# Gated cross-attention block: the fourth block's maxima ahead of a hidden tile's low part, the next group's statistics earlier

## The chip, the cores and the metric

The kernel runs on one core of one Trainium2 chip. The metric is device time in microseconds (us). The engines are named as in the profile: PE is TensorE (PEld its weight loads), DVE is VectorE, ACT is ScalarE, POOL is GpSimd, SP is SyncE, whose queue issues all the DMAs here.

## The reference

A transformer block on 32 sequences of 128 tokens with 256 features, in float32. Cut to what matters:

```python
x = x + tanh(g_xattn) * attention(ctx, ctx, layernorm(x), mask)   # 16 heads of depth 16
h = bitlinear(n, w_fc) + gate * (n @ v.T @ fast_b.T @ u.T)        # n = layernorm(x), 1024 hidden
r = maximum(h, 0)
x = x + tanh(g_ffn) * bitlinear(r * r, w_proj)
```

`layernorm` subtracts the mean over the 256 features and divides by the root of the variance plus 1e-5; `bitlinear` multiplies by weights rounded to -1, 0, 1 and a scale.

## The kernel before

The 32 sequences are worked in 8 **groups** of 4 sequences (b = 0 to 3), 512 tokens each. The work of a group is cut into named steps, and a table written by hand, `period`, sets their order. An entry is (distance, name, arguments): in the period of group g, the step is done for group g + distance. So one period holds attention steps of group g (distance 0), feed-forward steps of groups g-1 and g-2, and loads, statistics and projections of groups g+1 and g+2. A period has four lists, `block0` to `block3`, one for each sequence b. Every engine walks the same table (`walk`) and takes from it only the steps that it has a function for, in this order; the engines meet only at semaphores. Each engine does its instructions in order, so one that waits holds up all behind it. Groups 3 to 5 run in a loop; the others are unrolled. The period of group 0 has no feed-forward steps (distance below 0), that of group 6 has none of distance 2, that of group 7 none of distance 1 or 2; a tail follows.

The steps that the text speaks of:

- `S1` (PE, line 609): scores of one sequence in a first pass, 16 heads into the four banks of `bank_score`. `Max` (DVE, line 965) takes the row maxima of the scores, in two halves, (b, 0) and (b, 1). `Shift` (PE, line 618) turns them, `MaxRow` (ACT, line 793) copies them out, `ShiftLoad` (SP, line 464) puts them by 4 DMAs as one more row into `q_stack`, and `S2` (PE, line 631) makes the scores again with the maxima subtracted. `Exp` (ACT), `Mix` (PE, line 647), `Evict` (ACT) follow. `S2` of sequence b also waits until both halves of `Max` of sequence b+1 are taken.
- `Turn4` (PE, line 654) turns the mix of a sequence, `Norm4` (DVE, lines 972 and 975) divides by the sum and writes `attn`, `Turn2` (PE, line 660) turns `attn` back, `AttnHigh` (ACT, line 812) and `AttnLow` (DVE, line 980) split it into two parts, `Out` (PE, line 534) projects it, `OutSum` (DVE, lines 987 and 990) adds the residual and counts the statistics of the second norm.
- For each of the 8 hidden tiles u of the feed-forward part: `Up` (PE, lines 708 and 711), `Relu` (ACT, lines 840 and 845, which also writes the square's high part `sq_hi`), `Square` (POOL, line 1079), `SqLow` (DVE, line 1022, the square minus its high part). `SqLow` u waits for `Square` u; `Square` u waits for `Relu` u and for `SqLow` u-2; `Relu` u waits for `Square` u-2. `Down` multiplies the tiles by the second weights.
- For the first norm of a coming group: `XLoad` (SP, line 448) loads `x_in`, `XStats` (DVE, lines 930 to 936) makes mean and variance of its 4 sequences, `XRstd` (POOL, lines 1048 and 1051) adds epsilon and raises to the power -0.5, `XNorm` (DVE, line 942) normalises.
- `XVal` (PE, line 534, into `bank_x`) projects the values of the next group, `StackQ` and `StackK` (SP, lines 471 and 485) spread queries and keys of the next group over partitions by 8 and 9 DMAs.

Of the kernel before, what the change touches and what calls it, by code (L numbers as in the profile page):

```python
# [57 lines left out]
def period(before, after):  # L58

    block0 = [
        (-2, "Keep", 1),
        (0, "S1", 0),
        (-1, "Turn4", 2),
        (0, "Max", 0, 0), (-1, "Norm4", 2),
        (-2, "Up", 7), (-2, "Relu", 7), (-2, "Square", 7),  # L70
        (-1, "Turn3", 0), (-1, "NtHigh", 0),
        (-1, "Turn2", 2), (-1, "AttnHigh", 2), (0, "Max", 0, 1), (-1, "AttnLow", 2),
        (0, "XVal", 2), (-2, "SqLow", 6),
        (-1, "S2", 3), (-1, "Exp", 3, 0), (-1, "Exp", 3, 1), (0, "ValSum", 2), (-1, "NtLow", 0),
        (-1, "Out", 2), (-1, "OutSum", 2), (-2, "SqLow", 7),
        (1, "XTurn", 0),
        (0, "Shift", 0), (0, "MaxRow", 0), (0, "ShiftLoad", 0), (1, "XTHigh", 0), (1, "XTLow", 0),
        (-2, "Down", 0),
        (-1, "Mix", 3, 0), (-1, "Mix", 3, 1), (-1, "Evict", 3), (-2, "Gain", 0), (-2, "Sum", 0),
        (1, "XTurn", 1), (1, "XTHigh", 1), (1, "XTLow", 1), (0, "ResBias", 0),  # L80
        (-2, "Down", 1), (-2, "Gain", 1), (-2, "Sum", 1),
        (0, "StackQ", 1), (0, "StackK", 1), (-2, "Store", 0), (2, "XLoad"),
    ]
    block1 = [
        (0, "S1", 1),
        (-1, "Turn4", 3),
        (0, "Max", 1, 0), (-1, "Norm4", 3),
        (-2, "Down", 2), (0, "Max", 1, 1),
        (-1, "Turn2", 3), (-1, "AttnHigh", 3), (-1, "AttnLow", 3),
        (0, "XVal", 3), (1, "CtxHigh"), (0, "ValSum", 3), (-2, "Gain", 2), (-2, "Sum", 2), (1, "CtxLow"),  # L90
        (0, "S2", 0), (0, "Exp", 0, 0), (0, "Exp", 0, 1),
        (-1, "Out", 3), (-1, "OutSum", 3), (-1, "Stats2", 1), (-1, "Rstd2", 1),
        (1, "XProj", 0), (1, "Bias", 0),
        (0, "Shift", 1), (0, "MaxRow", 1), (0, "ShiftLoad", 1), (0, "Load", 1),
        (-2, "Down", 3), (-1, "Norm2", 1),
        (0, "Mix", 0, 0), (0, "Mix", 0, 1), (0, "Evict", 0), (-2, "Gain", 3), (-2, "Sum", 3), (-2, "Store", 1),
        (1, "XProj", 1), (1, "Bias", 1), (2, "CLoad"),
    ]
    block2 = [
        (0, "ResBias", 1), (-1, "Keep", 0),  # L100
        (0, "S1", 2),
        (0, "Turn4", 0),
        (0, "Max", 2, 0), (0, "Norm4", 0),
        (-1, "Turn3", 1), (-1, "NtHigh", 1), (-1, "NtLow", 1),
        (1, "XProj", 2), (1, "Bias", 2),
        (0, "Turn2", 0), (0, "AttnHigh", 0), (0, "Max", 2, 1),
        (-1, "LowRank"), (-1, "LowHigh"), (0, "AttnLow", 0), (-1, "LowLow"),
        (0, "S2", 1), (0, "Exp", 1, 0), (0, "Exp", 1, 1), (1, "StackQ", 0),
        (0, "Out", 0), (0, "OutSum", 0),
        (-1, "Up", 0),  # L110
        (0, "Shift", 2), (0, "MaxRow", 2), (0, "ShiftLoad", 2), (-1, "Relu", 0), (-1, "Square", 0),
        (1, "XProj", 3), (1, "Bias", 3), (1, "StackK", 0), (-1, "SqLow", 0),
        (0, "Mix", 1, 0), (0, "Mix", 1, 1), (0, "Evict", 1), (2, "XStats"), (2, "XRstd"),
        (-1, "Up", 1), (-1, "Relu", 1), (-1, "Square", 1),
    ]
    block3 = [
        (-1, "SqLow", 1),
        (0, "S1", 3),
        (0, "Turn4", 1),
        (0, "Max", 3, 0), (0, "Norm4", 1),  # L120
        (-1, "Up", 2), (-1, "Relu", 2), (-1, "Square", 2),
        (1, "XVal", 0),
        (0, "Turn2", 1), (0, "AttnHigh", 1), (0, "Max", 3, 1), (0, "AttnLow", 1),
        (-1, "Up", 3), (-1, "Relu", 3), (-1, "Square", 3), (-1, "SqLow", 2), (1, "ValSum", 0),
        (0, "S2", 2), (0, "Exp", 2, 0), (0, "Exp", 2, 1),
        (0, "Out", 1), (0, "OutSum", 1), (0, "Stats2", 0), (0, "Rstd2", 0), (-1, "SqLow", 3),
        (-1, "Up", 4),
        (0, "Shift", 3), (0, "MaxRow", 3), (0, "ShiftLoad", 3), (-1, "Relu", 4), (-1, "Square", 4), (1, "Load", 0),
        (2, "XNorm"),
        (-1, "Up", 5),  # L130
        (0, "Mix", 2, 0), (0, "Mix", 2, 1), (0, "Evict", 2), (-1, "Relu", 5), (-1, "Square", 5), (-1, "SqLow", 4),
        (0, "Norm2", 0),
        (-1, "Up", 6), (-1, "Relu", 6), (-1, "Square", 6), (-1, "SqLow", 5),
        (1, "XVal", 1), (1, "ValSum", 1),
    ]
    if not before:
        block0 += [(0, "Ternary", 0)]
        block1 += [(0, "OverHalf", 2), (0, "LowWeights", 0)]
        block2 += [(0, "OverHalf", 3), (0, "LowWeights", 1), (0, "Ternary", 1)]
        block3 += [(0, "LowWeights", 2)]  # L140
    return [step for block in (block0, block1, block2, block3) for step in block if -before <= step[0] <= after]
# [71 lines left out]
def walk(engine, stages):  # L213

    def run(g, steps):
        for distance, name, *arg in steps:
            if name in stages:
                stages[name](g + distance, *arg)

    run(0, stages_before())  # L220
    run(0, period(0, 2))
    run(1, period(1, 2))
    run(2, period(2, 2))
    with engine.Fori(3, GROUPS - 2) as g:
        run(g, period(2, 2))
    run(GROUPS - 2, period(2, 1))
    run(GROUPS - 1, period(2, 0))
    run(GROUPS - 1, tail())
# [913 lines left out]
```

## Time and profile before

| | |
|---|---|
| median of 3 runs | 520.35 us (518.19 to 521.26) |
| profiled execution | 519.18 us, span 517.4 us |
| PE busy | 441.6 us (85%) |
| DVE busy | 302.4 us (58%) |
| ACT busy | 253.7 us (49%) |
| POOL busy | 184.9 us (36%) |
| chain that ended last | PE 52%, issue 20%, DVE 11%, POOL 8%, ACT 4% |
| PE waiting for `attn` (line 660 for line 975) | 23.7 us in 14 waits, the longest 3.8 us |
| DVE `SqLow` (line 1022) waiting for `Square` | 51.0 us in 31 waits |

A busy PE is matmuls in flight, not the array at its peak. The shares of the chain say on which engine the work lay that ended last, followed back from the end; "issue" in it is time in which the engine waited for nothing that the profile shows. The granted clock of PE is given as a share of 2.4 GHz, so 0.50 is 1.2 GHz. The profiled execution took 1.8 us more than its span.

### The profile page before, as it was taken

What the parts mean: (1) busy time and instruction counts of PE and PEld (TensorE: products, weight loads), DVE (VectorE), ACT (ScalarE), POOL (GpSimd) and SP (SyncE); (2) the same over time, 40 slices, a digit from 0 to 9 for tenths busy, and PEclk for the clock granted to TensorE, in tenths of its full rate; (3) what the DMA queues carried; (4) which work ended last, traced back from release to release, by engine and by line L of the source; (5) the groups of instructions that cost most, each with busy time, mean ns of one, the idle gap of its engine ahead of it and who ended that gap; (6) DMA issues with size and microseconds to landing.
All of it is one profiled execution on the core that took longest, in us unless ns stands there. A gap on an engine that the chain in (4) does not pass through costs nothing.

```text
span 517.4 us, 13127 instructions
## 1 busy us (share of the span) xinstructions
PE 441.6 (85%) x4968; PEld 362.2 (70%) x4968; DVE 302.4 (58%) x621; ACT 253.7 (49%) x409; POOL 184.9 (36%) x205
## 2 busy tenths in 40 slices
PE   1687188667989998899899989999899999979986
PEld 0366066555767976798688868887688778857885
DVE  4065756664677545855586555655775466555544
ACT  2450033235565365735573556446653674368624
POOL 5101423412153423433342434333444143236444
PEclk9995569779999998999999997999899999999999
DMA  6810013101410241015101510042102210210001
GB/s 209 280 31 13 1 43 120 49 2 43 124 24 23 63 140 30 23 34 156 36 29 30 155 37 26 15 114 77 23 27 60 60 36 22 58 44 2 22 22 41
DMA packets 32430, 30.31 MB, mean 59 GB/s; under 512 B 6368, under 2 KB 29944, under 8 KB 32384
## 3 DMA queue, kind: packets, MB, share of 16 engines
q1 hardware_dynamic: 32384, 29.69, 20.2%
q8 instruction: 30, 0.49, 0.4%
q14 instruction: 16, 0.13, 0.1%
HBM read 16.80 MB, written 4.21 MB: 41 GB/s over the span
## 4 chain that ended last, share of the span: by engine, by line
PE 52%; issue 20%; DVE 11%; POOL 8%; ACT 4%; SPq 2%; DMA 1%; POOLq 0%; DVEq 0%; ACTq 0%
PE bank_x L534 7%; PE bank_f L708 7%; PE bank_score L631 6%; PE bank_f L735 4%; PE bank_mix L647 4%; PE bank_mix L534 4%; PE bank_f L736 4%; POOL square L1079 4%; PE bank_score L609 4%; DVE maxima L965 4%; ACT relu L840 2%; PE bank_f L711 2%; PE bank_mix L654 2%; PE bank_x L566 1%; PE bank_mix L660 1%
## 5 line engine op out<-in xcount | busy, mean ns | idle before, releaser
L1079 POOL TENSOR_TENSOR square<-relu 128x512 f32<-128x512 f32 (+1 forms) x72 | 72.6, 1009 | 90.1 <-ACT relu L840 87.9
L965 DVE TENSOR_REDUCE maxima<-bank_score 128x8 f32<-128x1024 f32 x64 | 77.8, 1218 | 32.8 <-PE bank_score L609 32.8
L1022 DVE TENSOR_TENSOR sq_lo<-square,sq_hi 128x512 fp32r<-128x512 f32 (+1 forms) x72 | 48.5, 678 | 51.1 <-POOL square L1079 51.0
L799 ACT ACTIVATE probs<-bank_score 128x1024 f32<-128x1024 f32 x64 | 62.0, 1022 | 21.9 <-PE bank_score L631 21.5
L840 ACT ACTIVATE relu<-bank_f,fc_scale 128x512 f32<-128x512 f32 (+1 forms) x72 | 45.4, 631 | 36.2 <-PE bank_f L711 36.1
L1085 POOL TENSOR_TENSOR kept<-y,kept 128x256 f32<-128x256 f32 x32 | 23.7, 741 | 89.7 <-DVE y L1028 89.6
L735 PE MATMUL bank_f<-pj_tern,sq_hi 128*128 128x256 f32 x200 | 50.6, 291 | 0.0
L736 PE MATMUL bank_f<-pj_tern,sq_lo 128*128 128x256 f32 x200 | 48.6, 281 | 0.0
L708 PE MATMUL bank_f<-nt_hi,fc_tern 128*128 128x512 f32 (+1 forms) x144 | 47.6, 413 | 0.0
L631 PE MATMUL bank_score<-q_stack,k_stack 18*128 18x128 f32 x1024 | 41.1, 301 | 3.4 <-DVE maxima L965 1.8
L631 PEld LDWEIGHTS bank_score<-q_stack,k_stack 18*128 18x128 f32 x1024 | 34.9, 203 | 12.6 <-issue 8.7
L845 ACT ACTIVATE sq_hi<-relu 128x512 fp32r<-128x512 f32 (+1 forms) x72 | 42.0, 584 | 2.3
L708 PE MATMUL bank_f<-nt_lo,fc_tern 128*128 128x512 f32 (+1 forms) x144 | 42.7, 378 | 0.0
L609 PE MATMUL bank_score<-k_stack,q_stack 17*128 17x128 f32 x1024 | 39.4, 292 | 2.0 <-issue 2.0
L1063 POOL TENSOR_TENSOR res<-res,bias_o 128x256 f32<-128x256 f32 x32 | 23.9, 769 | 46.0 <-DMA res<-in_x 46.0
L609 PEld LDWEIGHTS bank_score<-k_stack,q_stack 17*128 17x128 f32 x1024 | 33.1, 194 | 10.2 <-issue 8.5
L807 ACT ACTIVATE mix_t<-bank_mix 128x512 f32<-128x512 f32 x32 | 19.2, 598 | 40.8 <-PE bank_mix L647 40.6
L647 PE MATMUL bank_mix<-probs,vals 128*32 128x128 f32 x1024 | 36.0, 283 | 3.2 <-ACT max_rows L793 3.2
L735 PEld LDWEIGHTS bank_f<-pj_tern,sq_hi 128*128 128x128 f32 x200 | 37.8, 189 | 1.2 <-issue 0.7
L736 PEld LDWEIGHTS bank_f<-pj_tern,sq_lo 128*128 128x128 f32 x200 | 37.8, 189 | 0.0
L812 ACT ACTIVATE at_hi<-bank_mix 128x256 fp32r<-128x256 f32 x32 | 12.2, 380 | 52.0 <-PE bank_mix L660 51.9
L786 ACT ACTIVATE qk<-bank_x,bias_qk 128x512 f32<-128x512 f32 x32 | 21.9, 686 | 30.9 <-PE bank_x L534 30.9
(132 smaller groups left out, 896.0 us busy)
## 6 DMA issues: line engine op xcount, KB each, us to landing
x_in<-in_x SPq DMA_DIRECT2D x8, 512.0 KB, 3.9
c_in<-in_ctx_t SPq DMA_DIRECT2D x8, 512.0 KB, 4.7
res<-in_x SPq DMA_DIRECT2D x16, 256.0 KB, 2.8
q_stack<-qk SPq DMA_DIRECT2D x128, 32.0 KB, 2.0
k_stack<-qk SPq DMA_DIRECT2D x128, 32.0 KB
out_x<-kept SPq DMA_DIRECT2D x16, 256.0 KB, 3.0
q_stack<-max_rows SPq DMA_DIRECT2D x128, 2.0 KB
fc_in<-in_w_fc_t SPq DMA_DIRECT2D x1, 1024.0 KB, 8.1
```

Of the source, the lines that this page charges most:

```text
L534: mm = pe.matmul(dst, lhs, rhs, start=n == 0, stop=n == len(pairs) - 1)
L609: mm = pe.matmul(bank_score[:, r, j * SEQ:(j + 1) * SEQ], q_stack[rows, j, toks], k_stack[rows, j, toks], start=True, stop=True)
L631: mm = pe.matmul(bank_score[:, r, j * SEQ:(j + 1) * SEQ], k_stack[rows, j, toks], q_stack[rows, j, toks], start=True, stop=True)
L647: mm = pe.matmul(bank_mix[STRIP * j:STRIP * (j + 1), quarter * SEQ:(quarter + 1) * SEQ], vals[:, b, h, :], probs[:, h, :], start=True, sto ...
L708: pe.matmul(dst, fc_tern[:, k, hid], t[:, k, cols], start=n == 0, stop=False)
L735: pe.matmul(dst, sq_hi[:, u, toks], pj_tern[:, u, :], start=u == 0, stop=False)
L736: mm = pe.matmul(dst, sq_lo[:, u, toks], pj_tern[:, u, :], start=False, stop=u == HC - 1)
L799: act.activation(probs[:, 8 * t:8 * (t + 1), :].rearrange("p h t -> p (h t)"), bank_score[:, 2 * t:2 * t + 2, :].rearrange("p r n -> p (r ...
L840: act.activation(relu[:, u % 2, cols], bank_f[:, u % 2, 0:cols.stop - cols.start], ACT.Relu, scale=fc_scale[:, u:u + 1]).then_inc(relu_mad ...
L965: dve.tensor_reduce(maxima[:, b, 0:HEADS].rearrange("p (j r) -> p r j", r=QUARTERS)[:, 2 * t:2 * t + 2, :], bank_score[:, 2 * t:2 * t + 2, ...
L1022: dve.tensor_tensor(sq_lo[:, u, cols], square[:, u % 2, cols], sq_hi[:, u, cols].bitcast(F32), ALU.subtract).then_inc(sq_lo_made, 1)
L1079: pool.tensor_tensor(square[:, u % 2, cols], relu[:, u % 2, cols], relu[:, u % 2, cols], ALU.mult).then_inc(square_made, 1)
```

## The change

`XStats` of group g+2 goes from behind `Evict` of sequence 1 to right behind `OutSum` of sequence 0 in `block2`; `XRstd` is written behind `Square` 0; and `SqLow` 1 leaves the head of `block3` and comes behind `AttnLow` of sequence 1, before `SqLow` 2. One line less in the table moves all later lines of the file up by one.

```diff
@@ block2
-        (0, "Out", 0), (0, "OutSum", 0),
+        (0, "Out", 0), (0, "OutSum", 0), (2, "XStats"),
         (-1, "Up", 0),
-        (0, "Shift", 2), (0, "MaxRow", 2), (0, "ShiftLoad", 2), (-1, "Relu", 0), (-1, "Square", 0),
+        (0, "Shift", 2), (0, "MaxRow", 2), (0, "ShiftLoad", 2), (-1, "Relu", 0), (-1, "Square", 0), (2, "XRstd"),
         (1, "XProj", 3), (1, "Bias", 3), (1, "StackK", 0), (-1, "SqLow", 0),
-        (0, "Mix", 1, 0), (0, "Mix", 1, 1), (0, "Evict", 1), (2, "XStats"), (2, "XRstd"),
+        (0, "Mix", 1, 0), (0, "Mix", 1, 1), (0, "Evict", 1),
         (-1, "Up", 1), (-1, "Relu", 1), (-1, "Square", 1),
     ]
     block3 = [
-        (-1, "SqLow", 1),
         (0, "S1", 3),
         (0, "Turn4", 1),
         (0, "Max", 3, 0), (0, "Norm4", 1),
         (-1, "Up", 2), (-1, "Relu", 2), (-1, "Square", 2),
         (1, "XVal", 0),
-        (0, "Turn2", 1), (0, "AttnHigh", 1), (0, "Max", 3, 1), (0, "AttnLow", 1),
+        (0, "Turn2", 1), (0, "AttnHigh", 1), (0, "Max", 3, 1), (0, "AttnLow", 1), (-1, "SqLow", 1),
```

On DVE, from the end of `OutSum` 0 in `block2` to the second `Max` of sequence 3 in `block3`, the order before was this (`x_and_norm` is the tile that holds `x1`):

```order
L987 TENSOR_TENSOR x_and_norm<-bank_mix,res 128x256
L990 BN_STATS n_stat<-x_and_norm 128x6
L1022 TENSOR_TENSOR sq_lo<-square,sq_hi 128x512
L930 BN_STATS x_stat<-x_in 128x6 x4
L934 MEMSET hold 128x1
L936 BN_AGGR x_mean<-x_stat 128x2 x4
L1022 TENSOR_TENSOR sq_lo<-square,sq_hi 128x512
L965 TENSOR_REDUCE maxima<-bank_score 128x2x4
L972 RECIPROCAL denom<-bank_mix 128x16
L975 TENSOR_TENSOR attn<-bank_mix,denom 128x256
L965 TENSOR_REDUCE maxima<-bank_score 128x2x4
```

And now, in the same place:

```order
L986 TENSOR_TENSOR x_and_norm<-bank_mix,res 128x256
L989 BN_STATS n_stat<-x_and_norm 128x6
L929 BN_STATS x_stat<-x_in 128x6 x4
L933 MEMSET hold 128x1
L935 BN_AGGR x_mean<-x_stat 128x2 x4
L1021 TENSOR_TENSOR sq_lo<-square,sq_hi 128x512
L964 TENSOR_REDUCE maxima<-bank_score 128x2x4
L971 RECIPROCAL denom<-bank_mix 128x16
L974 TENSOR_TENSOR attn<-bank_mix,denom 128x256
L964 TENSOR_REDUCE maxima<-bank_score 128x2x4
```

The four statistics and their aggregates stand before `SqLow` 0 instead of behind it, and the second `sq_lo` row, `SqLow` 1, is gone from ahead of the maxima.

Further on in the same block, DVE had this from `AttnLow` 1 on:

```order
L980 TENSOR_TENSOR at_lo<-bank_mix,at_hi 128x256
L1022 TENSOR_TENSOR sq_lo<-square,sq_hi 128x512
L957 TENSOR_TENSOR vals<-bank_x,bias_v 128x16x16
L987 TENSOR_TENSOR x_and_norm<-bank_mix,res 128x256
L990 BN_STATS n_stat<-x_and_norm 128x6
```

and has this now:

```order
L979 TENSOR_TENSOR at_lo<-bank_mix,at_hi 128x256
L1021 TENSOR_TENSOR sq_lo<-square,sq_hi 128x512 x2
L956 TENSOR_TENSOR vals<-bank_x,bias_v 128x16x16
L986 TENSOR_TENSOR x_and_norm<-bank_mix,res 128x256
L989 BN_STATS n_stat<-x_and_norm 128x6
```

`SqLow` 1 and `SqLow` 2 now stand together. The orders of PE, ACT, POOL and SP are the same before and after: between `Square` 0 and `Square` 1 POOL had `XRstd` already, and no DMA is moved.

## Rows read from the trace of the kernel before

**Rows 1.** Chain of waits, block 3 of group 3: start us, us, what.

```profile
247.26 1.05 POOL square L1079
...
248.94 1.40 DVE x_stat L930 x4
250.47 0.29 DVE x_mean L936 x3
...
252.19 1.05 POOL square L1079
...
253.87 1.22 DVE maxima L965
```

**Rows 2.** Timeline of PE: before each Turn2 of sequence 1, groups 2 to 7.

```profile
200.37 0.44 PE L660 MATMUL bank_mix<-ident,attn 128*128 128x128 f32 x2 [2.04 <-DVE attn L975]
...
255.77 0.44 PE L660 MATMUL bank_mix<-ident,attn 128*128 128x128 f32 x2 [2.31 <-DVE attn L975]
...
308.77 0.44 PE L660 MATMUL bank_mix<-ident,attn 128*128 128x128 f32 x2 [2.32 <-DVE attn L975]
...
364.88 0.69 PE L660 MATMUL bank_mix<-ident,attn 128*128 128x128 f32 x2 [2.31 <-DVE attn L975]
...
417.53 0.44 PE L660 MATMUL bank_mix<-ident,attn 128*128 128x128 f32 x2 [0.82 <-DVE attn L975]
...
465.84 0.44 PE L660 MATMUL bank_mix<-ident,attn 128*128 128x128 f32 x2 [1.53 <-DVE attn L975]
```

**Rows 3.** Timeline of DVE: block 2 and 3 of group 3, and one row of group 1.

```profile
156.82 1.58 DVE L1022 TENSOR_TENSOR sq_lo<-square,sq_hi 128x512 fp32r<-128x512 f32 x1 [0.93 <-POOL square L1079]
...
239.14 1.23 DVE L965 TENSOR_REDUCE maxima<-bank_score 128x8 f32<-128x1024 f32 x1 [3.00 <-PE bank_score L609]
...
245.52 0.43 DVE L990 BATCH_NORM_STATS2 n_stat<-x_and_norm 128x6 f32<-128x256 f32 x1
...
253.26 0.69 DVE L1022 TENSOR_TENSOR sq_lo<-square,sq_hi 128x512 fp32r<-128x512 f32 x1 [2.51 <-POOL square L1079]
...
259.41 0.42 DVE L987 TENSOR_TENSOR x_and_norm<-bank_mix,res 128x256 f32<-128x256 f32 x1 [1.30 <-PE bank_mix L534]
```

**Rows 4.** Timeline of PE: first-pass scores and S2 in groups 3 and 7.

```profile
237.81 1.17 PE L609 MATMUL bank_score<-k_stack,q_stack 17*128 17x128 f32 x32
...
249.82 1.17 PE L609 MATMUL bank_score<-k_stack,q_stack 17*128 17x128 f32 x32
...
257.29 1.17 PE L631 MATMUL bank_score<-q_stack,k_stack 18*128 18x128 f32 x32
...
461.39 1.17 PE L609 MATMUL bank_score<-k_stack,q_stack 17*128 17x128 f32 x32
```

**Rows 5.** Groups 1 to 5 behind Turn2: length, busy us of five engines, PE clock, DMA share, GB/s.

```profile
146.00:150.00 4.00, 2.79 (x40) 2.18 (x41) 3.51 (x7) 1.51 (x3) 0.69 (x2) 1.00 0.25 58
...
200.40:205.40 5.00, 5.00 (x46) 3.94 (x47) 2.32 (x4) 2.41 (x4) 1.04 (x1) 0.66 0.19 45
...
255.90:260.40 4.50, 4.50 (x51) 3.62 (x52) 3.12 (x8) 3.21 (x5) 1.04 (x1) 1.00 0.20 46
...
308.80:316.60 7.80, 7.80 (x52) 6.25 (x53) 4.59 (x12) 3.65 (x6) 1.97 (x3) 0.57 0.09 21
...
364.90:369.70 4.80, 4.80 (x46) 3.73 (x47) 2.41 (x4) 2.22 (x4) 1.04 (x1) 0.68 0.15 34
```

**Rows 6.** Timelines of SP's queue (groups 0, 3), PE (group 0) and POOL (group 3).

```profile
90.62 2.24 SPq L464 DMA_DIRECT2D q_stack<-max_rows  x4
...
93.97 1.28 PE L631 MATMUL bank_score<-q_stack,k_stack 18*128 18x128 f32 x32 [1.22 <-DMA q_stack<-max_rows]
...
235.23 0.42 SPq L448 DMA_DIRECT2D x_in<-in_x  x1
...
250.49 2.24 SPq L464 DMA_DIRECT2D q_stack<-max_rows  x4
...
253.55 1.30 POOL L1079 TENSOR_TENSOR square<-relu 128x512 f32<-128x512 f32 x1 [0.32 <-ACT relu L840]
```

## The prediction

> **What bounds the kernel now.** I read the page first: PE is busy for 85% of the span and holds most of the chain that ended last, so what counts is where PE stands still, and where its clock is low. The list of PE's waits then shows one name on top, the wait of `Turn2` (line 660) for `attn`. The timeline of PE places it: in groups 1 to 7 there is such a gap before the `Turn2` of sequence 1 in block 3, of 2.04, 2.04, 2.31, 2.32, 2.31, 0.82 and 1.53 us (the rows are those of groups 2 to 7; that of group 1 reads like that of group 2) [rows 2]. In the steady loop hardly another gap of PE is left.
>
> The chain of waits through group 3 tells what the gap is made of [rows 1]. POOL's `Square` 0 ends at 247.26 + 1.05 = 248.31. DVE does `SqLow` 0, and only then the statistics of the group after next, from 248.94 to 250.47 + 0.29 = 250.76. POOL's `XRstd` waits for them and stands in POOL's order ahead of `Square` 1, which so begins at 252.19, 1.43 us after the statistics. DVE's `SqLow` 1 has waited 2.51 us for it and begins at 253.26 [rows 3]. Behind it in DVE's order stands the first half of `Max` 3, at 253.87 [rows 1]. Its scores had been ready since 249.82 + 1.17 = 250.99 [rows 4]. `Norm4` follows, and `Turn2` comes 255.77 - 253.87 = 1.90 us after the start of `Max` [rows 1, 2]. PE had run out of other work at 255.77 - 2.31 = 253.46. So DVE, with 58% of busy time, holds PE up, by order and not by load.
>
> **The change, part by part.** No instruction is added or removed; PE, ACT, POOL and SP keep their orders. Only DVE's order changes, in two places.
>
> *`XStats` ahead of `SqLow` 0.* `OutSum` 0 ends at 245.52 + 0.43 = 245.95 [rows 3]. The statistics take 250.76 - 248.94 = 1.82 us [rows 1], so they end at about 247.8. `Square` 0 ends at 248.31, so they lie whole in time in which DVE waited, at no cost. POOL can do `XRstd` right behind `Square` 0; with at most the 1.43 us of now it is over by 249.8, and `Square` 1 can begin from then on, as soon as its `Relu` is done, instead of at 252.19. The cover is the wait of DVE for `Square` 0; were it gone, the 1.82 us would delay `SqLow` 0 to 250.1, which with its 0.69 us still ends before the scores at 250.99. The statistics also need `x_in`, whose load is issued at 235.23, over 10 us before [rows 6].
>
> *`SqLow` 1 behind `AttnLow` 1.* `Max` 3 no longer waits for `Square` 1. In another place DVE took up such scores 239.14 - (237.81 + 1.17) = 0.16 us after their end [rows 3, 4], so it starts at 250.99 + 0.16 = 251.15, and `Turn2` could start at 251.15 + 1.90 = 253.05. PE is free only at 253.46: **the gap is gone whole**, with 0.4 us to spare. In terms of `S1`'s start that is 1.17 + 0.16 + 1.90 = 3.23 us later, and PE's own work after it takes 253.46 - 249.82 = 3.64 us. Groups 1, 2, 4, 5 and 6 have the same work between `S1` and `Turn2`; I take their gaps whole too: 2.04 + 2.04 + 2.31 + 2.32 + 2.31 + 0.82 = 11.84 us. Group 6 has no statistics in it, only the second move. In group 7 `XVal` of a next group is missing, PE is free sooner, and `Turn2` can start at 461.39 + 3.23 = 464.62 instead of 465.84 [rows 2, 4]: 1.22 us of its 1.53. Together **13.1 us**.
>
> What the moved `SqLow` 1 costs in its new place: 0.6 to 0.7 us of DVE [rows 3], between `AttnLow` 1 and `OutSum` 1. There DVE had 1.30 us of idle time before it took `OutSum` [rows 3], which moves up with PE. So it is hidden, with 0.6 us left. `Square` 3 waits for it, but also for the `Relu` of an `Up` that comes behind `Turn2`, later still.
>
> What is late next. `S2` 2 moves from 257.29 [rows 4] up by 2.31 to 254.98. It needs both halves of `Max` 3: the second stands right behind the write of `attn`, so it starts no later than `Turn2` could, and ends by 253.05 + 1.22 = 254.27. It needs the max rows of `ShiftLoad` 2, which SP issues from 250.49 to 252.73, bound by the 8 DMAs ahead of them. In group 0, where `S2` did wait for them, it began 93.97 - (90.62 + 2.24) = 1.11 us after the last issue [rows 6]. By that they are there at 253.84, and 1.1 us are to spare. No other wait that I find is nearer, and from `S2` on every engine's work follows PE's at the same distance as now.
>
> *The clock.* Behind three of the seven gaps, in groups 2, 4 and 5, PE ran for a while at a granted clock of 0.66, 0.57 and 0.68, thus in part at 1.2 GHz; in groups 1 and 3 it stayed at 1.00 [rows 5]. PE is busy throughout the three stretches, so a stretch of length L at clock c loses L x (1 - c): 5.00 x 0.34 = 1.70, 7.80 x 0.43 = 3.35, 4.80 x 0.32 = 1.54, together **6.6 us**. That fits the distances of the `Turn2` rows [rows 2]: 53.0 us from group 3 to 4, with no drop, and 56.11 us from 4 to 5. Each fall followed a standstill of 2 us or more; the gaps of 0.82 and 1.53 us brought none. With the gaps gone I expect the falls to go too. The bounds are nothing and, if one fall not seen here were also avoided in most runs, some 3 us more; I take 6.6 as the row that bears on it directly. The Trainium skill, TensorE: Matmul & The Clock Gate, part 4 on transposes, says that transposes don't count as work for the clock gate as matmuls do; `Turn4` and `Turn2` are such. By that rule alone a full PE could still fall there, and the sum would be 13.1 us without the 6.6. The row of group 3, at 1.00 despite the gap and both transposes, speaks for weighing it low.
>
> Two-input work on DVE beside POOL can cost: one `SqLow` next to POOL's squares took 1.58 instead of 0.69 us [rows 3]. `Square` 2 keeps its start at 253.55 and, beside no `SqLow`, should take the 1.05 us of the first instead of 1.30 [rows 1, 6], so until 254.6. `AttnLow` stands ahead of `SqLow` 1 and behind the maxima that end by 254.27, and takes some 0.4 us, so `SqLow` 1 starts at about 254.7: they just miss each other. If they met, 0.9 us would go against the 0.6 left, 0.3 us for each of 7 groups, 2 us in all. The Trainium skill, GPSIMD Engine Reference, section 1, says that the two engines share their memory interfaces when DVE has two inputs; the 1.58 agrees, and the maxima and statistics with their one input would be free of it.
>
> **The sum.** 13.1 + 6.6 = 19.7 us. The profiled execution took 519.18 us (span 517.4 and 1.8 around it) and would take 499.5; it is 1.2 us below the median of the three runs, 520.35, from which the same sum gives **500.7 us**.
>
> **The rivals.**
>
> *The clock falls anyway.* The gaps vanish, but PE falls to 1.2 GHz about as often as now. For it: two of five gaps of 2 us or more brought no fall, so something beside the gap decides. Against it: every fall stands right behind a long gap, and none in the dense stretches. Time: 520.35 - 13.1 = 507.2 us. Chance 0.15. The transpose rule above would act in this way.
>
> *The gap moves to `S2`.* Max rows or the second maxima come late, and PE waits 0.5 to 1.5 us there in each of 7 groups: 3.5 to 10.5 us given back, so 504 to 511 us. Against it stand 1.1 us and 0.7 us to spare. Chance 0.08.
>
> *No gain.* DVE's order does not decide after all, and another input of `Norm4` or `Turn2` is late. The one other input, `Turn4` of sequence 1, follows `S1` by half a microsecond and is done before `Max` ends. Time 520. Chance 0.02.
>
> *Slower.* One mechanism: DMA of the max rows. `S2` 2 now asks for them 2.31 us sooner; if the 4 DMAs came more than 1.1 us later than in group 0's row, PE would wait, and if they came over 3.4 us later, the whole gap of 2.3 us would be back, with DVE's work also bunched behind it. The gap would then stand in all 7 groups at 2.3 us or above, and if a fall of the clock of 2.2 us (6.6 / 3) followed it in every one, that is 4 falls more: 520.35 + 8.8 = 529 us. It decides at `S2` of sequence 2. Nothing in the rows shows such landings. Chance 0.02.
>
> **How the numbers follow.** The forecast has the rest, 0.73, with its own range of 498 to 504 us (group 7's remainder, the contention of 2 us, a fall more or less of the clock). The range for 8 in 10 reaches to the clock rival and half of the second: 497 to 508.5 us. About 0.5%, 2.6 us, is what a measurement of this kernel can tell from no change. Only the last two rivals and a sliver of the second end there: faster 0.96, same 0.02, slower 0.02.
>
> **What would show it.** In the profile after: the `Turn2` rows of sequence 1 in groups 1 to 6 have no idle time before them, that of group 7 about 0.3 us; `Max` 3's first half starts 0.2 us after its scores; `XRstd` begins right behind `Square` 0; the starts of `Turn2` lie 50.7 us apart in the loop (53.0 - 2.3); the clock stands at 1.00 from the second period on; `OutSum` 1 still has idle time before it. I would be wrong if a wait of `S2` for `q_stack` or for the maxima appears, if `SqLow` 1 takes 1.5 us and `OutSum` 1 comes late, or if the clock falls within a stretch in which PE never stood still.

## The result

The changed kernel takes 499.54 us in the median of 4 runs (497.32 to 500.66), the kernel before 519.97 us beside it (518.19 to 521.26): a ratio of 0.9604, with a 95% interval of 0.9556 to 0.9652. It is **20.4 us faster**; 19.7 us were forecast, and a time of 500.7. The profiled execution took 500.66 us, its span is 498.9. A run over 1.5% above the fastest of the same kernel counts as slow; the medians below leave such runs out, which are two of the six of xstats_only and two of the four of max_plus3.

The page of the changed kernel, head, busy rows, clock digits and chain:

```profile
span 498.9 us, 13127 instructions
...
PE 438.3 (88%) x4968; PEld 361.4 (72%) x4968; DVE 302.8 (61%) x621; ACT 252.9 (51%) x409; POOL 189.4 (38%) x205
...
PEclk9995559758899999999999999999999999999999
...
PE 69%; issue 12%; DVE 9%; ACT 5%; POOL 1%; SPq 1%; DMA 1%; ACTq 0%; POOLq 0%; DVEq 0%
```

The same instructions are done; the chain that ended last now runs through PE for 69% instead of 52%, and through POOL for 1% instead of 8%. From the twelfth slice on, the clock digit is 9 throughout (90% or more).

The timeline of DVE in group 3, from the statistics of `OutSum` 0 on; it answers to [rows 3]:

```profile
241.52 0.43 DVE L989 BATCH_NORM_STATS2 n_stat<-x_and_norm 128x6 f32<-128x256 f32 x1
241.87 1.39 DVE L929 BATCH_NORM_STATS2 x_stat<-x_in 128x6 f32<-128x256 f32 x4
...
244.34 0.69 DVE L1021 TENSOR_TENSOR sq_lo<-square,sq_hi 128x512 fp32r<-128x512 f32 x1 [0.67 <-POOL square L1078]
247.08 1.23 DVE L964 TENSOR_REDUCE maxima<-bank_score 128x8 f32<-128x1024 f32 x1 [2.04 <-PE bank_score L608]
...
250.79 1.28 DVE L1021 TENSOR_TENSOR sq_lo<-square,sq_hi 128x512 fp32r<-128x512 f32 x2
...
252.90 0.42 DVE L986 TENSOR_TENSOR x_and_norm<-bank_mix,res 128x256 f32<-128x256 f32 x1 [0.49 <-PE bank_mix L533]
```

The statistics lie in what was idle time: DVE still waits 0.67 us for `Square` 0 after them. Before `Max` 3 it now waits 2.04 us for the scores, where the scores had waited for it. `SqLow` 1 and 2 take 1.28 us together, and 0.49 us of idle time is left ahead of `OutSum` 1.

The timeline of PE in the same place, to be held against [rows 2, 4]:

```profile
245.84 1.17 PE L608 MATMUL bank_score<-k_stack,q_stack 17*128 17x128 f32 x32
...
249.31 0.38 PE L659 MATMUL bank_mix<-ident,attn 128*128 128x128 f32 x2
...
299.81 0.38 PE L659 MATMUL bank_mix<-ident,attn 128*128 128x128 f32 x2
...
350.31 0.38 PE L659 MATMUL bank_mix<-ident,attn 128*128 128x128 f32 x2
...
447.33 0.44 PE L659 MATMUL bank_mix<-ident,attn 128*128 128x128 f32 x2 [0.23 <-DVE attn L974]
```

The `Turn2` rows of sequence 1 have no bracket any more, so no idle time before them, in groups 1 to 6; group 7 keeps 0.23 us. They stand 50.5 us apart in the loop; it was 53.0 without a fall of the clock and 56.1 with one, and 50.7 was forecast. Behind them the clock holds, in the windows of busy time and granted clock behind the `Turn2` of groups 3, 4 and 5 (columns as in [rows 5]):

```profile
249.30:254.00 4.70, 4.70 (x54) 3.82 (x53) 3.74 (x11) 4.03 (x7) 2.37 (x2) 1.00 0.19 43
299.80:304.50 4.70, 4.70 (x54) 3.82 (x53) 3.74 (x11) 4.17 (x7) 2.37 (x2) 1.00 0.22 51
350.30:355.00 4.70, 4.70 (x54) 3.82 (x53) 3.74 (x11) 4.17 (x7) 2.37 (x2) 1.00 0.23 51
```

**Where the time came from.** The first scores of sequence 3 in group 1 start at 141.54 before and at 145.07 now. Up to there only the first move has acted, and only on the order of DVE. From there to the end it is 517.4 - 141.54 = 375.9 us before and 498.9 - 145.07 = 353.8 now: 22.0 us in the changed part. The gaps give 2.04 + 2.04 + 2.31 + 2.32 + 2.31 + 0.82 + (1.53 - 0.23) = 13.1. The three falls give the 6.6 worked out in the prediction. A third part was not foreseen: two gaps of PE one block later, behind groups 1 and 2, are gone, 0.93 + 1.04 = 2.0 us. Together 21.7 of 22.0; 3.5 us were lost again in the first part. The kernel before had these rows, the first of them the gap of group 1 that counts into the 13.1:

```profile
147.21 0.44 PE L660 MATMUL bank_mix<-ident,attn 128*128 128x128 f32 x2 [2.04 <-DVE attn L975]
160.55 0.44 PE L660 MATMUL bank_mix<-ident,attn 128*128 128x128 f32 x2 [0.93 <-DVE attn L975]
...
215.34 0.44 PE L660 MATMUL bank_mix<-ident,attn 128*128 128x128 f32 x2 [1.04 <-DVE attn L975]
```

The busy time of PE over the same stretch tells the two causes apart in another way. The same 4068 matmuls kept it busy for 347.35 us before and 340.24 now, which is 7.1 us for the clock. Its idle time fell from 28.5 to 13.6 us, which is 14.9 for all gaps, against 13.1 + 2.0.

### The profile page after: what moved, and what is told of

Same layout as the page of the kernel before. It is cut to its first block, busy times and chain, and to the rows that moved or that the text cites. A ratio compares the mean times of both kernels' runs of the same rounds, so it can differ in the third digit from the quotient of the medians.

```text
span 498.9 us, 13127 instructions
## 1 busy us (share of the span) xinstructions
PE 438.3 (88%) x4968; PEld 361.4 (72%) x4968; DVE 302.8 (61%) x621; ACT 252.9 (51%) x409; POOL 189.4 (38%) x205
## 4 chain that ended last, share of the span: by engine, by line
PE 69%; issue 12%; DVE 9%; ACT 5%; POOL 1%; SPq 1%; DMA 1%; ACTq 0%; POOLq 0%; DVEq 0%
PE bank_x L533 11%; PE bank_f L707 11%; PE bank_score L608 7%; PE bank_mix L646 6%; PE bank_score L630 6%; PE bank_mix L533 5%; PE bank_f L734 5%; PE bank_f L735 5%; PE bank_mix L653 3%; PE bank_f L710 3%; ACT relu L839 2%; DVE maxima L964 2%; PE bank_f L533 2%; PE bank_x L565 2%; DVE x_in L941 1%
## 5 line engine op out<-in xcount | busy, mean ns | idle before, releaser
L1078 POOL TENSOR_TENSOR square<-relu 128x512 f32<-128x512 f32 (+1 forms) x72 | 75.3, 1047 | 85.0 <-ACT relu L839 82.4
L1021 DVE TENSOR_TENSOR sq_lo<-square,sq_hi 128x512 fp32r<-128x512 f32 (+1 forms) x72 | 46.0, 651 | 22.6 <-POOL square L1078 22.5
L707 PE MATMUL bank_f<-nt_hi,fc_tern 128*128 128x512 f32 (+1 forms) x144 | 46.1, 401 | 0.0
L608 PE MATMUL bank_score<-k_stack,q_stack 17*128 17x128 f32 x1024 | 40.9, 300 | 3.7 <-issue 3.7
L608 PEld LDWEIGHTS bank_score<-k_stack,q_stack 17*128 17x128 f32 x1024 | 34.5, 201 | 12.0 <-issue 10.3
L630 PE MATMUL bank_score<-q_stack,k_stack 18*128 18x128 f32 x1024 | 40.0, 295 | 3.0 <-DVE maxima L964 2.6
L630 PEld LDWEIGHTS bank_score<-q_stack,k_stack 18*128 18x128 f32 x1024 | 33.9, 197 | 11.4 <-issue 7.9
L707 PE MATMUL bank_f<-nt_lo,fc_tern 128*128 128x512 f32 (+1 forms) x144 | 41.4, 368 | 0.0
L646 PEld LDWEIGHTS bank_mix<-probs,vals 128*32 128x32 f32 x1024 | 26.8, 111 | 11.5 <-issue 9.0
```

The source lines that it names most:

```text
L608: mm = pe.matmul(bank_score[:, r, j * SEQ:(j + 1) * SEQ], q_stack[rows, j, toks], k_stack[rows, j, toks], start=True, stop=True)
L630: mm = pe.matmul(bank_score[:, r, j * SEQ:(j + 1) * SEQ], k_stack[rows, j, toks], q_stack[rows, j, toks], start=True, stop=True)
L646: mm = pe.matmul(bank_mix[STRIP * j:STRIP * (j + 1), quarter * SEQ:(quarter + 1) * SEQ], vals[:, b, h, :], probs[:, h, :], start=True, sto ...
L707: pe.matmul(dst, fc_tern[:, k, hid], t[:, k, cols], start=n == 0, stop=False)
L1021: dve.tensor_tensor(sq_lo[:, u, cols], square[:, u % 2, cols], sq_hi[:, u, cols].bitcast(F32), ALU.subtract).then_inc(sq_lo_made, 1)
L1078: pool.tensor_tensor(square[:, u % 2, cols], relu[:, u % 2, cols], relu[:, u % 2, cols], ALU.mult).then_inc(square_made, 1)
```

## The experiments

All were timed beside the kernel before; of pool_pause there is a single execution. The first part of a program (up to the `S1` of sequence 3 in group 1) turned out to vary by several microseconds between executions; where profiles are compared, I therefore also give the time from that `S1` to the end of the span, **the rest**: 375.9 us before, 353.8 for the changed kernel.

**after_again: the changed kernel once more.** No edit.

> The changed kernel once more. If the 1.3 us by which its first Turn2 of group 1 came later (148.54 against 147.21, although a gap of 2.04 us ahead of it was gone) is chance of the clock in the code that the change leaves alone, the start of that Turn2 moves by a microsecond or more from execution to execution and the time from there to the end does not: 350.4 us again. If the change itself makes the start later, it stays at 148.5. Time: 499.5, between 497 and 501.

It took 498.27 us (494.83 to 501.84, 6 runs), ratio 0.9585 (0.9541 to 0.9629). The `S1` starts at 145.46, hardly elsewhere than at 145.07, so this run alone did not show the first part to vary; the rest is 500.1 - 145.46 = 354.6 us, 0.8 us longer than in the first profile, because one of the two gaps one block later was back. DVE's `SqLow` 5 of group 1 took 1.58 us, and PE waited 0.92 us behind it:

```profile
158.49 1.58 DVE L1021 TENSOR_TENSOR sq_lo<-square,sq_hi 128x512 fp32r<-128x512 f32 x1 [0.93 <-POOL square L1078]
...
162.21 0.44 PE L659 MATMUL bank_mix<-ident,attn 128*128 128x128 f32 x2 [0.92 <-DVE attn L974]
```

The later runs say more of the first part. With the orders of the changed kernel up to there, the `S1` starts at 138.81 (xstats_only), 141.06 (sqlow_twice), 141.14 (max_plus2) and 146.75 us (after_pause); with those of the kernel before at 142.38 (pool_pause) and 142.79 (sqlow_only). The 3.5 us lie within this spread and ask for no cause in the change.

**sqlow_only: the second move alone.**

```diff
@@ block3, against the kernel before
-        (-1, "SqLow", 1),
...
-        (0, "Turn2", 1), (0, "AttnHigh", 1), (0, "Max", 3, 1), (0, "AttnLow", 1),
+        (0, "Turn2", 1), (0, "AttnHigh", 1), (0, "Max", 3, 1), (0, "AttnLow", 1), (-1, "SqLow", 1),
```

> Only SqLow 1 moved; the statistics stay behind Evict of sequence 1 and so behind SqLow 0. Theory: what held Max 3 was SqLow 1 in front of it, and the statistics end 0.3 us before the scores are there (250.76 against 250.99 in group 3), so this part alone takes all seven gaps away: 499 to 501 us, equal to the changed kernel within 1 us. Rival: both parts are needed, because XRstd still holds Square 1 until 252.2 and something behind it is late: gaps of a microsecond or more stay, and the time is 505 us or above.

It took 499.27 us (6 runs), ratio 0.9607 (0.9569 to 0.9646), the same as the changed kernel. No gap is left before the `Turn2` of sequence 1 in groups 1 to 6. Timeline of DVE, group 3:

```profile
242.66 1.40 DVE L929 BATCH_NORM_STATS2 x_stat<-x_in 128x6 f32<-128x256 f32 x4
...
244.19 0.28 DVE L935 BATCH_NORM_AGGREGATE x_mean<-x_stat 128x2 f32<-128x6 f32 x3
244.77 1.23 DVE L964 TENSOR_REDUCE maxima<-bank_score 128x8 f32<-128x1024 f32 x1 [0.30 <-PE bank_score L608]
```

The statistics stand late, right ahead of `Max` 3, and are over 0.30 us before its scores are there. This part alone does all the work; the first move buys nothing measurable beside it but slack, 2.04 instead of 0.30 us. The rest is 498.2 - 142.79 = 355.4 us, 1.6 more than in the changed kernel, and one place has it: the clock fell in the tail, behind two short gaps in a row, as the timeline of PE and the windows there show.

```profile
455.94 0.44 PE L659 MATMUL bank_mix<-ident,attn 128*128 128x128 f32 x2 [0.49 <-DVE attn L974]
...
458.25 0.73 PE L533 MATMUL bank_mix<-w_hi,at_hi 128*128 128x256 f32 x2 [0.76 <-DVE at_lo L979]
```

```profile
458.00:460.00 2.00, 1.75 (x8) 1.75 (x9) 1.52 (x4) 0.00 (x0) 0.00 (x0) 0.59 0.00 0
460.00:462.00 2.00, 2.00 (x12) 2.00 (x11) 1.14 (x3) 1.28 (x3) 0.00 (x0) 0.56 0.00 0
```

That is 2.00 x 0.41 + 2.00 x 0.44 = 1.7 us. The changed kernel has the same two gaps (0.50 and 0.75 us) with no fall behind them, and so has after_again (0.48 and 0.76).

**xstats_only: the first move alone.**

```diff
@@ block2, against the kernel before
-        (0, "Out", 0), (0, "OutSum", 0),
+        (0, "Out", 0), (0, "OutSum", 0), (2, "XStats"),
...
-        (0, "Mix", 1, 0), (0, "Mix", 1, 1), (0, "Evict", 1), (2, "XStats"), (2, "XRstd"),
+        (0, "Mix", 1, 0), (0, "Mix", 1, 1), (0, "Evict", 1),
```

(`XRstd` is written behind `Square` 0, which changes nothing on POOL.)

> Only the statistics moved; SqLow 1 stays ahead of Max 3. Theory: Square 1 starts about 0.9 us after the scores of sequence 3 begin, ends at 1.9, SqLow 1 ends at 2.5, so Turn2 comes 4.5 us after the scores begin where PE is free at 3.64: a gap of about 0.85 us is left in groups 1 to 5, those of groups 6 (0.82) and 7 (1.53) stay. Gain 11.0 - 4.3 = 6.8 us, and the falls of the clock go too, since no gap is as long as 2 us: 506 to 508 us. Rival on the clock (falls come whatever the gaps): 513 us.

It took 503.68 us (501.71 to 508.54, 4 runs); the ratio over all six runs is 0.9754 (0.9694 to 0.9815). It is faster than the kernel before and slower than the changed one, but by how much the times say only roughly, and they lie 2 to 4 us below the 506 to 508 expected. The profile says more. Timelines of POOL, DVE and PE in group 3:

```profile
242.50 1.04 POOL L1079 TENSOR_TENSOR square<-relu 128x512 f32<-128x512 f32 x1 [0.79 <-ACT relu L840]
...
243.58 0.69 DVE L1022 TENSOR_TENSOR sq_lo<-square,sq_hi 128x512 fp32r<-128x512 f32 x1 [2.74 <-POOL square L1079]
244.19 1.22 DVE L965 TENSOR_REDUCE maxima<-bank_score 128x8 f32<-128x1024 f32 x1
...
246.08 0.44 PE L660 MATMUL bank_mix<-ident,attn 128*128 128x128 f32 x2 [0.82 <-DVE attn L975]
```

`Square` 1 now waits for its `Relu` and no longer for the statistics; `SqLow` 1 is still in front of the maxima, and 0.82 us of the gap stays in each of groups 1 to 5, where 0.85 was expected, as in group 6, which never had statistics there; group 7 keeps its 1.53. The clock stands at 1.00 behind all of them in this execution, which is the fastest of the six. The others took up to 9.4 us longer, somewhat more than the 7.9 us between the shortest and the longest first part, so falls of the clock in some of them are not excluded. The rest is 499.9 - 138.81 = 361.1 us, 14.8 less than before, 2.0 of it from the two gaps one block later, which are absent here too. So each move alone shortens the same wait: by the rest it is 14.8 us for the one, 20.5 for the other and 22.0 for both, not the sum.

**max_plus1, max_plus2, max_plus3: the gap brought back by size.** One, two or three more maxima ahead of `Max` 3 in the changed kernel, into a tile of their own; `1` stands for the number:

```diff
+                if (b, t) == (3, 0) and not (isinstance(g, int) and g == 0):
+                    for i in range(1):
+                        dve.tensor_reduce(spare[:, i, :].rearrange("p (j r) -> p r j", r=2),
+                                          bank_score[:, 0:2, :].rearrange("p r (j k) -> p r j k", j=4), AX_X, ALU.max,
+                                          negate=True)
```

> The changed kernel with one more taking of maxima (1.14 us of DVE each, into a tile of its own) ahead of the first half of Max 3, in groups 1 to 7. Theory: Turn2 had 0.4 us to spare, so a gap of about 1.14 - 0.4 = 0.7 us comes back in groups 1 to 6 and 1.4 in group 7, some 5.8 us, and no fall of the clock, as none followed gaps of 0.8 to 1.5 us: 505 to 506 us. Rival (DVE's order doesn't bound Turn2 but PE's own work does, with more to spare): below 502 us.

> The changed kernel with three more such maxima in groups 1 to 7: 3.4 us of DVE. Gaps of about 3.0 us come back in groups 1 to 6 and 3.7 in group 7, some 22 us. Theory on the clock (a long standstill of PE is what brings the fall): falls to 1.2 GHz behind most of these gaps, more often than 3 in 7, each costing about 2 us: 499.5 + 22 + 10 = 531 us, and the clock is below 1.00 in at least four stretches behind Turn2. Rival (the falls are not tied to the gaps): 521 to 523 us with a clock of 1.00 behind most gaps.

> The changed kernel with two more maxima ahead of Max 3 in groups 1 to 7, between the runs with one (gaps of 0.64 us, no fall of the clock) and three (gaps of 2.90 us, a fall behind all seven). Gaps of 0.64 + 1.13 = 1.77 us in groups 1 to 6 and 2.5 in group 7: 13.1 us in all, so 499.5 + 13.1 = 512.6 us without a fall. Theory: falls come behind some gaps of about 2 us, as in the kernel before, and none behind shorter ones, so one to three falls of 2 to 3 us: 515 to 520 us. Rival (a fall needs more than 2 us): 512 to 513 us and the clock at 1.00 behind all gaps of 1.77.

They took 505.33 (4 runs), 511.93 (4 runs) and 535.07 us (2 runs, 538.68 and 531.45; the profile is of the first). The kernel before took 519.25 us beside max_plus1 and max_plus3, and 520.06 beside max_plus2. The gaps before `Turn2` of sequence 1 in group 3, from the timelines of PE (those of the other groups from 1 to 6 read the same to 0.01 us), first of max_plus1:

```profile
250.08 0.44 PE L660 MATMUL bank_mix<-ident,attn 128*128 128x128 f32 x2 [0.63 <-DVE attn L980]
```

of max_plus2:

```profile
251.30 0.44 PE L660 MATMUL bank_mix<-ident,attn 128*128 128x128 f32 x2 [1.76 <-DVE attn L980]
```

and of max_plus3:

```profile
259.30 0.69 PE L660 MATMUL bank_mix<-ident,attn 128*128 128x128 f32 x2 [2.90 <-DVE attn L980]
```

The first maxima cost 1.14 us of DVE and make a gap of 0.63: so 0.5 us were to spare where 0.4 was worked out. Each further one makes the gap 1.13 or 1.14 us longer: DVE's time ahead of `Max` 3 passes to PE one for one, beyond that spare. The time of max_plus1 is the 505 to 506 us expected.

The windows (columns as in [rows 5]) of max_plus2 behind the gaps of groups 1, 4 and 7:

```profile
147.00:152.00 5.00, 5.00 (x53) 3.99 (x53) 4.20 (x12) 4.06 (x7) 1.64 (x2) 1.00 0.14 33
303.00:308.00 5.00, 4.25 (x49) 3.51 (x50) 4.22 (x10) 2.96 (x5) 1.20 (x2) 1.00 0.20 46
...
457.30:460.30 3.00, 2.93 (x11) 2.00 (x14) 2.77 (x5) 0.46 (x2) 0.00 (x0) 0.50 0.00 0
```

and those of max_plus3 behind the gaps of groups 1 to 7:

```profile
147.90:152.90 5.00, 4.84 (x44) 3.87 (x45) 3.10 (x6) 2.60 (x4) 1.04 (x1) 0.63 0.12 27
204.40:209.40 5.00, 4.93 (x47) 3.83 (x48) 3.15 (x7) 2.42 (x4) 1.04 (x1) 0.71 0.13 31
259.20:267.00 7.80, 7.70 (x49) 6.24 (x50) 4.30 (x12) 3.64 (x5) 1.04 (x1) 0.50 0.08 18
317.00:322.00 5.00, 4.91 (x46) 3.82 (x47) 3.15 (x7) 2.41 (x4) 1.04 (x1) 0.71 0.12 26
371.80:381.00 9.20, 9.09 (x53) 7.25 (x54) 5.70 (x15) 3.93 (x7) 2.26 (x3) 0.50 0.06 14
429.40:434.40 5.00, 4.92 (x46) 3.86 (x47) 3.12 (x6) 2.41 (x4) 1.04 (x1) 0.69 0.14 32
481.00:490.00 9.00, 8.90 (x52) 7.14 (x53) 4.48 (x11) 3.73 (x6) 2.15 (x3) 0.50 0.00 0
```

With gaps of 1.77 us the clock stayed at 1.00 behind all six; only the one of group 7, 2.48 us, was followed by 0.50. My expectation of one to three falls among the six was wrong and its rival right. With gaps of 2.90 us (3.61 in group 7) a fall followed every one of the seven. There I had expected 531 us and got 535.07, and 538.68 in the profile. Its rest is 536.9 - 141.52 = 395.4 us, 41.6 more than in the changed kernel; the gaps themselves make 6 x 2.90 + 3.61 - 0.23 = 20.8, which leaves 20.8 us for seven falls, 3.0 each and not the 2.2 of the kernel before. PE's busy time in the rest agrees: 361.0 against 340.24 us.

**sqlow_twice: the moved step doubled in its new place.** Against the changed kernel:

```diff
+                if u == 1 and pair is None:
+                    dve.tensor_tensor(spare[:, :], square[:, 1, :], sq_hi[:, 1, :].bitcast(F32), ALU.subtract)
```

> The changed kernel with SqLow 1 done twice in its new place (once more into a tile of its own, 0.6 us of DVE). Theory: 0.49 us of idle time of DVE is left ahead of OutSum 1, so OutSum comes 0.1 to 0.2 us late per group, which PE's two Ups behind Out cover: no change, 499 to 501 us. Rival (the new place is as tight as the old one): 0.6 us in each of 7 groups, 504 us.

It took 499.66 us (4 runs), ratio 0.9624 (0.9582 to 0.9665), no change. In the timeline of DVE in group 2 `OutSum` 1 now has no bracket: the idle time ahead of it is used up, and PE has no wait in this place. The rest is 496.3 - 141.06 = 355.2 us, 1.4 more than in the changed kernel, because here both gaps one block later are back, with 0.93 and 1.02 us.

```profile
196.92 0.68 DVE L1023 TENSOR_TENSOR spare<-square,sq_hi 128x512 fp32r<-128x512 f32 x1
197.52 1.29 DVE L1024 TENSOR_TENSOR sq_lo<-square,sq_hi 128x512 fp32r<-128x512 f32 x2
199.06 0.41 DVE L987 TENSOR_TENSOR x_and_norm<-bank_mix,res 128x256 f32<-128x256 f32 x1
```

**pool_pause and after_pause: who goes first, POOL or DVE.** A small POOL addition ahead of `Square` 6, in the kernel before and in the changed one:

```diff
                 need(pool, sq_lo_made, n - 1)
+                if u == 6 and pair is None:
+                    pool.tensor_tensor(pause[:, :], eps[:, :], eps[:, :], ALU.add)
```

> The kernel before, with a small POOL addition (128x4, into a tile of its own) ahead of Square 6. In the profile before, SqLow 5 of groups 1 and 2 took 1.58 us beside Square 6, and PE then waited 0.93 and 1.04 us for attn in the next block; in the changed kernel it took 0.69 us and the waits were absent. Theory: at the end of Square 5 the two engines race for shared memory interfaces, and POOL going straight on won in those groups. With the pause DVE wins: SqLow 5 takes 0.7 us in groups 1 and 2 and the two gaps in block 0 vanish, about 2 us. Rival: those gaps came from elsewhere and stay at 0.9 to 1.0 us.

Its one execution took 519.66 us. In group 1 of the kernel before, the timeline of POOL has the two squares in one row:

```profile
155.57 2.28 POOL L1079 TENSOR_TENSOR square<-relu 128x512 f32<-128x512 f32 x2 [1.09 <-ACT relu L840]
```

and in pool_pause the timelines of POOL and DVE read:

```profile
156.42 1.21 POOL L1082 TENSOR_TENSOR square<-relu 128x512 f32<-128x512 f32 x1 [1.09 <-ACT relu L841]
157.66 0.20 POOL L1081 TENSOR_TENSOR pause<-eps 128x4 f32<-128x4 f32 x1
157.81 1.48 POOL L1082 TENSOR_TENSOR square<-relu 128x512 f32<-128x512 f32 x1
...
157.67 0.73 DVE L1023 TENSOR_TENSOR sq_lo<-square,sq_hi 128x512 fp32r<-128x512 f32 x1 [0.93 <-POOL square L1082]
```

`SqLow` 5 starts at the very end of `Square` 5. Before, POOL went straight on with `Square` 6 and DVE took 1.58 us [rows 3]; with 0.2 us between the squares DVE took 0.73, and it was `Square` 6 that grew, to 1.48. PE's gaps of 0.93 and 1.04 us one block later were gone behind both groups. The rest is 517.9 - 142.38 = 375.5 us and not 2 us less than before, since of the three falls of the clock, again in groups 2, 4 and 5, the one in group 2 lasted longer. The windows behind them lose 9.45 x 0.36 + 10.40 x 0.33 + 5.30 x 0.29 = 3.4 + 3.4 + 1.5 = 8.4 us; in the kernel before it was 1.7 in group 2 and 6.6 in all:

```profile
200.55:210.00 9.45, 9.45 (x72) 7.36 (x76) 5.30 (x14) 5.08 (x8) 3.03 (x4) 0.64 0.10 23
309.60:320.00 10.40, 10.32 (x89) 8.03 (x90) 5.86 (x16) 5.25 (x9) 3.46 (x4) 0.67 0.07 16
365.70:371.00 5.30, 5.23 (x47) 4.10 (x48) 2.76 (x6) 2.66 (x5) 1.04 (x1) 0.71 0.14 31
```

> The changed kernel with the small POOL addition ahead of Square 6. In one of two profiles of the changed kernel, and in one with SqLow 1 done twice, SqLow 5 of group 1 or 2 still took 1.58 us and PE waited 0.92 to 1.02 us behind it. Theory: the pause makes DVE win each time; it saves 0 to 2 us in an execution, so a median of 498 to 499 us, not to be told from the changed kernel by the time, but no SqLow of over 1 us in the profile. Rival: the pause itself delays the last squares and costs 0.2 us per group, 501 us.

It took 499.71 us (495.79 to 502.15, 6 runs), ratio 0.9606 (0.9556 to 0.9655). No `SqLow` took over 0.82 us in the profile, as expected, but the median is not below that of the changed kernel; the 0 to 2 us drown in what the first part varies by. No version tried is faster than the changed kernel by anything that can be told.

## Why the prediction was right

*The gap and its cause.* Right. DVE's order held up PE: more work in front of `Max` 3 lengthens the gap one for one (max_plus1 to 3), and `SqLow` 1 taken from there removes it (sqlow_only). The term of 13.1 us was measured as 13.1; group 7's remainder was worked out as 0.3 and is 0.23.

*The two parts.* The first was forecast to cost nothing, the second to take the gap whole. Both hold. What the text did not say, although it follows from its numbers, is that the second part alone is enough; the run says it.

*The clock.* The term of 6.6 us held: no fall is left behind a `Turn2` of groups 1 to 7, and PE was busy for 7.1 us less. The reason given, that the falls come from long standstills, is shown by the gaps put back at this place: none behind 0.63, 0.82 or 1.77 us, three of five behind 2.04 to 2.32 us (in groups 2, 4 and 5 in both profiles with that order), all behind 2.90. It is not the whole of it. Why group 3 was spared with 2.31 us and group 2 was not with 2.04 stays open. One fall in the tail of sqlow_only followed gaps of only 0.49 and 0.76 us, so a lone long gap is not needed, and what decides there stays open too. As a bound for single falls the 2.2 us taken from three of them was too small; with longer gaps they cost 3.0. The rival by which the clock falls anyway did not come about. Beside it stood the Trainium skill (TensorE: Matmul & The Clock Gate, part 4), by which transposes don't count as busy time of PE in the way that matmuls do. In this kernel the stretches of groups 1 to 7 with `Turn4` and `Turn2` in them stay at 1.00 wherever the gap is 1.77 us or shorter, so it changed no term of the sum; for the fall in the tail, which had transposes and short gaps before it, no run tells the two apart.

*What is late next.* Nothing, as forecast. `S2` of sequence 2 begins at 250.78 without a wait, the last issue of its max rows ended at 245.95 + 2.24 = 248.19. The room ahead of `OutSum` 1 was put at 0.6 us and is 0.49; sqlow_twice shows that even using it up costs nothing. `Square` 2 and the moved `SqLow` 1 just miss each other, as worked out: 249.56 + 1.04 = 250.60 for the end of the one and 250.79 for the start of the others. The rival at `S2` and the slower one with it did not come about. The price of the slower one had been put too low: it counted the falls but not the longer gaps, 7 x 2.3 = 16.1 us against 13.4 before, so it would have been about 532 us and not 529.

*Missing from the sum.* The two gaps one block later, 2.0 us. The prediction quoted the 1.58 us of `SqLow` and used it only as a risk for the moved step, without following it to PE's wait behind it. That this saving is chance and not the change's is shown by the profiles with the changed kernel's orders: neither gap stands in the first one, one in after_again, and both in sqlow_twice, where `SqLow` 1 is doubled besides. They were also gone from the order before when `Square` 6 was held back by 0.2 us (pool_pause). Neither these gaps nor the first part, whose length varies by 7.9 us, are in the forecast, so a total that misses by only 0.7 us is in part luck. The Trainium skill, GPSIMD Engine Reference, section 1, says that DVE work with two inputs and POOL share memory interfaces; the 1.58 and 0.69 us of one and the same instruction agree.

## What to carry to other kernels

An engine with 58% of busy time can set the pace of one with 85%, by what stands in its queue in front of the one instruction that the busy engine waits for: look there for a step whose own input is late, and ask who needs it and when. Two moves that shorten the same wait don't add up, so try each alone. A gap of the matmul engine can cost more than its length, once it is long enough to bring a fall of the clock; here that was a third of the gain.

## What was not expected of the hardware

- At one place of the program the falls depend steeply on the gap: six gaps of 1.77 us brought none and gave four runs within 0.2 us (511.82 to 511.99); seven gaps of 2.90 us or more brought seven falls in the profile, with a time of 538.68 us there and 531.45 in another run.
- The same `SqLow`, ready at the moment at which POOL goes on to its next square, took 1.58 or 0.69 us from one execution of a program to the next (after_again and the first profile). Where it sits ahead of something that PE needs, 0.9 us pass on to PE.
- The first part of the program, in which the clock is at 1.2 GHz for much of the time, ended between 138.81 and 146.75 us in profiles of kernels with the same orders up to there. What decides it was not tried.
